# A Fourier neural operator on one core: two turns inside the pixel work, channels inside along h, two hidden buffers

**Profile.** The page is one execution under the profiler, slowest core; times in us unless marked ns, Lnnn a source line. Parts: engine busy times, 40 slices in busy tenths (PEclk is TensorE's granted clock), DMA queues, the critical chain, the costliest instruction groups (busy, mean ns, idle before and its releaser), DMA issues. The chain is left out here.

```text
span 6280.1 us, 120647 instructions
## 1 busy us (share of the span) xinstructions
PE 5188.4 (83%) x48958; PEld 3082.8 (49%) x48958; DVE 3442.5 (55%) x4681; ACT 3491.3 (56%) x5936; POOL 136.6 (2%) x21
## 2 busy tenths in 40 slices
PE   1888897788997789997689988499999995678576
PEld 0576671466772367773277773133333332256222
DVE  7666756777666776666866666500000003576655
ACT  2555657456646566446665547466666664345343
POOL 0000000100000000000000000000000000000000
PEclk9999999899999899999899999799999998899799
DMA  2000010000001100001000001100000000030000
GB/s 98 31 31 1 31 52 36 31 5 27 31 1 56 38 25 31 31 1 56 32 31 31 31 1 55 36 1 2 1 1 1 1 1 1 1 33 4 1 1 16
DMA packets 46368, 140.98 MB, mean 22 GB/s; under 512 B 38033, under 2 KB 40273, under 8 KB 41041
## 3 DMA queue, kind: packets, MB, share of 16 engines
q1 hardware_dynamic: 45840, 133.08, 6.0%
HBM read 127.36 MB, written 6.98 MB: 21 GB/s over the span
## 5 line engine op out<-in xcount | busy, mean ns | idle before, releaser
L1083 ACT ACTIVATE E<-att_ps 128x512 f32<-128x512 f32 x1278 | 750.3, 593 | 376.6 <-PE att_ps L1034 376.4
L514 PE MATMUL PS<-Z,conv_now 128*128 128x128 f32 x4096 | 805.3, 278 | 12.3 <-DVE Z L639 12.3
L515 PE MATMUL PS<-tab,ZW 96*128 96x128 f32 x4096 | 804.0, 278 | 0.0
L388 PE MATMUL PS<-SR,tab 128*128 128x512 f32 x1280 | 703.6, 636 | 118.9 <-ACT SR L576 89.9
L514 PEld LDWEIGHTS PS<-Z,conv_now 128*128 128x128 f32 x4096 | 667.0, 194 | 253.0 <-issue 218.4
L1034 PE MATMUL att_ps<-queries,XP 64*64 64x512 f32 x5112 | 723.6, 597 | 34.5 <-issue 32.2
L1046 PE MATMUL att_ps<-E,XB 64*64 64x512 f32 x5112 | 720.6, 605 | 18.7 <-ACT E L1083 11.7
L639 DVE SCALAR_TENSOR_TENSOR Z<-PS,vecs_now,SR 128x512 f32<-128x512 f32 x640 | 478.5, 748 | 412.7 <-ACT SR L580 412.7
L515 PEld LDWEIGHTS PS<-tab,ZW 96*128 96x128 f32 x4096 | 632.9, 194 | 0.0
L576 ACT ACTIVATE SR<-PS,vecs_now 128x512 f32<-128x512 f32 x640 | 435.7, 682 | 215.7 <-PE PS L515 192.0
L1098 DVE COPY sums_feature<-att_ps 128x512 f32<-128x512 f32 x18 | 12.4, 691 | 937.3 <-PE att_ps L1046 937.3
(11 more groups left out here) (248 smaller groups left out, 7291.2 us busy)
## 6 DMA issues: line engine op xcount, KB each, us to landing
WS<-in_spec SPq DMA_DIRECT2D x16, 4608.0 KB, 14.6
ZW<-in_pix SPq DMA_DIRECT2D x20, 2048.0 KB, 14.9
tpr<-in_tokprm SPq DMA_DIRECT2D x1, 2939.0 KB, 9.5
att<-XP SPq DMA_DIRECT2D x9, 256.0 KB, 4.0
mha_v<-att SPq DMA_DIRECT2D x8, 288.0 KB, 9.1
result<-H SPq DMA_DIRECT2D x1, 2240.0 KB, 12.0
hid<-in_txt SPq DMA_DIRECT2D x4, 308.0 KB, 3.9
hid<-Z SPq DMA_DIRECT2D x64, 16.0 KB
```

Source lines behind the costliest of these rows:

```text
L388: pe.matmul(PS[:, YB + v % VB, :], t("mean"), SQ[:, v % YB, :], start=True, stop=True).then_inc(var_done, 1)
L514: pe.matmul(block, conv[:, :], pixels(ZT, c)[:, HBLK * k:HBLK * k + HBLK, :], start=True, stop=False)
L515: mm = pe.matmul(block, TT[0:HBLK * KRI, g, 4 * j + k, :], table, start=False, stop=True)
L1083: act.activation(E[:, j % 4, :], ps[:, j % 4, :], ACT.Exp, accum_out=SUM[:, j, bass.ds(n, 1)]).then_inc(weighed, 1)
```

**Starting point.**

- median of three runs: 6293.59 us
- the profiled execution: its time, its span: 6281.86 us, 6280.1 us
- mean granted clock of TensorE: 0.932
- busy, share of the span: PE 83%, PEld 49%, DVE 55%, ACT 56%
- the operator's part of the span: about 0 to 3950 us
- table loads of ScalarE at the gelus of the norm (L568): 24, 1283 ns each
- one split of 512 pixels on DVE (L667, L669): three casts of 488, 424 and 423 ns, two subtractions of 690 and 689 ns
- DVE output of the MLP (L723): 751 ns

**Computes.**

```python
h = layer_norm(x @ fc0_w + fc0_b, ln0_g, ln0_b)
h = jnp.transpose(h, (0, 3, 1, 2))
for i in range(LAYERS):                                  # 4
    x1 = spectral_conv(h, w1, w2)                        # rfft2, 12 x 12 modes at two corners mixed by weights, irfft2
    x2 = jnp.einsum('bchw,oc->bohw', h, conv_w[i]) + conv_b[i][None, :, None, None]
    h = jnp.transpose(x1 + x2, (0, 2, 3, 1))
    h = layer_norm(h, ln_g[i], ln_b[i])
    if i < LAYERS - 1:
        h = gelu(h)
    h = jnp.transpose(h, (0, 3, 1, 2))
h = jnp.transpose(h, (0, 2, 3, 1))
h = gelu(h @ fc1_w + fc1_b)                              # 32 -> 128
h = gelu(h @ fc2_w + fc2_b)                              # 128 -> 64
return (h @ fc3_w + fc3_b)[..., 0]
```

**Change tried.** The gelus of eighths 4 and 5 move from the end of the norm to chunk 28, and their turns to chunk 30. The transform along h takes its columns as (mode, channel) instead of (channel, mode), and the transposes behind it read in the same order. In the MLP the hidden activations get two buffers in turn, in place of one, and TensorE's fc1 waits for each pair of images alone.

```diff
-        FINISH_AT = (20, 20, 20, 20, NCH + LAG - 1, NCH + LAG - 1, NCH + LAG - 1, NCH + LAG - 1)
-        TURN_AT = (18, 18, 18, 18, NCH, NCH, NCH, NCH)
+        FINISH_AT = (20, 20, 20, 20, 28, 28, NCH + LAG - 1, NCH + LAG - 1)
+        TURN_AT = (18, 18, 18, 18, 30, 30, NCH, NCH)
...
-        H1 = SQ[:, 0:4, :]
-        H2 = [RS[:, 0:2, :], RS[:, 2:4, :]]
+        H1 = [SR[:, 0:4, :], SR[:, 4:8, :]]
+        H2 = [SR[:, 8:10, :], YT0[:, :, :, :].rearrange("p y b x -> p (y b x)")[:, 2048:3072].rearrange("p (a n) -> p a n", n=CHUNK)]
...
-                                frm = U[side][rows, img, :, k0:k0 + 2 * HALF_KY - 1:2]
+                                frm = U[side][rows, img, :, k0:k0 + 2 * HALF_KY - 1:2].rearrange("p c k -> p k c")
...
-                        if i >= 1:
-                            pe.wait_ge(fc1_act, 2 * (b + i))
                         for im in range(TILE_IMG):
+                            if i >= 1 and im % 2 == 0:
+                                pe.wait_ge(fc1_act, 2 * (b + i) - 1 + im // 2)
...
-                                mm = pe.matmul(PS[64 * s:64 * s + 64, 4 + pair, :], q("fc2"), H1[:, 2 * pair + s, :], start=True, stop=True)
+                                mm = pe.matmul(PS[64 * s:64 * s + 64, 4 + pair, :], q("fc2"), H1[k % 2][:, 2 * pair + s, :], start=True, stop=True)
...
-                            if i >= 1:
-                                act.wait_ge(fc2_mm, 2 * (b + i - 1) + pair + 1)
-                            act.activation(H1[:, 2 * pair:2 * pair + 2, :], PS[:, 2 * pair:2 * pair + 2, :], ACT.Gelu, bias=q("fc1b")).then_inc(fc1_act, 1)
+                            if i >= 2:
+                                act.wait_ge(fc2_mm, 2 * (b + i - 2) + pair + 1)
+                            act.activation(H1[i % 2][:, 2 * pair:2 * pair + 2, :], PS[:, 2 * pair:2 * pair + 2, :], ACT.Gelu, bias=q("fc1b")).then_inc(fc1_act, 1)
...
-                                frm = PS[:, BANKS[half][2 * pair + g], 0:2 * HALF_KY * CH].rearrange("p (b c k) -> p b k c", b=2, c=CH)
+                                frm = PS[:, BANKS[half][2 * pair + g], 0:2 * HALF_KY * CH].rearrange("p (b k c) -> p b k c", b=2, c=CH)
```

**Estimate beforehand.** VectorE was to bound all three stages: its transposes along h, its splits in the MLP, its path after the pixel work. 6294 - 168 - 80 + 53 = 6099 us; predicted 6100 us, range 6030 to 6200.

**Effect.** Run time went down by 2.8%.

The changed kernel takes 6115.19 us (median, 6113.24 to 6117.52) beside 6295.57 us of the kernel before on the same chip: ratio 0.9716, 95% interval 0.969 to 0.9742, some 180 us less. The profiled execution has a span of 6113.8 us at a mean granted clock of 0.921 (before 6280.1 us, 0.932).

The account below looks back on a forecast made before the run.

Parts of the forecast that it names:

- Along h, forecast 168 us saved: Transform along h: contiguous reads double the matmul rate, VectorE's transposes then bind; 10.5 us saved in each of 16 layers.
- the price of strided reads: Matmuls along h: 504 ns instead of some 333 ns, put down to moving reads stepping 512 bytes between neighbouring columns.
- The rival: Whole kernel: free strided reads, row halves not overlapping, splits taking the MLP gain, stall staying; 6345 us; chance of slower 0.04.
- Pixel MLP, forecast 80 us saved: Pixel MLP: two buffers end ScalarE's 1.31 us waits, VectorE's splits then bind; 20 us saved for each of four groups.
- VectorE's splits of the next group's pixels would end last: Pixel MLP from the eighth step on: 32 splits of about 2.7 us and thirteen outputs, some 97 us, bind.
- forecast 3.4 us: Pixel MLP: ScalarE's step, freed by two buffers, falls from 4.44 us to about 3.4 us.
- Moved gelus, forecast 53 us lost: End of the norm: ScalarE stops at chunk 28, VectorE starves and turns late; 3.3 us lost in each of 16 norms.
- two more table loads in each of 16 norms: Norm, chunk 28: two more table loads, 1.28 us each, stop ScalarE along with two gelus (4 us).

**Why the prediction was right, and which size was off.**

The main cause of the gain is how TensorE reads its moving operand in the transform along h. Before, neighbouring columns lay 512 bytes apart; with the channels inside they lie side by side. With this order alone the kernel took 6124.15 us, 172 us less than before; the whole change brought 180 us.

- **Along h, forecast 168 us saved.** The prediction read the excess of a 192-column matmul record (504 ns, where its neighbours of 128 and 512 columns put it at about 333) as the price of strided reads, and let VectorE's transposes take over as the limit. The records fell to 330 ns and the transposes of a layer from 18.7 to 8.2 us, 10.5 us in each of 16 layers. A kernel that read in the new order but kept PSUM in the old one still saved 165 us: neither TensorE's writes nor VectorE's reads made the gain. The rival, that the reads cost nothing and the two row halves only failed to overlap, falls by the trace of the kernel before: the two halves start 7 ns apart, with a new pair every 328 ns, and every 162 ns after the change. The clock was full before and after (0.99 and 1.00).
- **Pixel MLP, forecast 80 us saved.** Alone, two hidden buffers saved 75 us, and one MLP of the whole change fell from 147.1 to 129.3 us, 18 us where 20 were forecast. That VectorE's splits of the next group's pixels would end last is so: in the first group of the changed kernel VectorE ran without a wait to the end, 7 us after ScalarE's last gelu, the next group's first matmul waited 4.19 us for the last split, and splits begun four steps earlier took about 15 us more off. The size that was off, though the sum does not hang on it, is the step that ScalarE and TensorE could reach without the splits: forecast 3.4 us, measured 3.73 us. The prediction had nothing for a wait on the second layer's output buffers: in every second step ScalarE waits 1.06 us until the third layer's matmuls have read the buffer that its next gelu overwrites. Hence the splits bound by 4 to 5 us a group only; by an estimate from the 32 steps, a step of 3.4 us would have left some fifteen.
- **Moved gelus, forecast 53 us lost.** Alone, at chunk 28 and with their turns at chunk 30, they cost 59 us. The reason was in the main as forecast: two gelus and two table loads stop ScalarE, VectorE waits 6.67 us for the next root that it scales with, and the two turns (VectorE's transposes of what these gelus wrote) come after that wait, when VectorE has no slack. The last turn ended 3.4 to 4.3 us later in the norms with gelu. With the turns moved into the wait (chunk 26) the loss was 28 us. One reading was wrong: the prediction counted two more table loads in each of 16 norms. Four of these, the first of each group, apply scale and shift and load no table for it; VectorE waits only 3.79 us there, yet the last turn still ended 3.9 us later: in the first norm of the kernel before VectorE had no idle time there that the wait could replace. That the same price held in these norms was luck.

The single parts add up: -172 - 75 + 59 = -188 us, and the ratios multiply to 0.9728 x 0.9882 x 1.0101 = 0.9710, within the interval of the whole change, 0.969 to 0.9742. The two gaining parts hid a loss: the change is faster in spite of its moved gelus, not by them.

**What to carry to other kernels.**

When a matmul's records are longer than other shapes of the same type let expect, and the clock is full, look at the step between its moving columns; here the order of an access pattern was worth 2.7% of the kernel and cost nothing. Work moved from the end of a stage into its middle helps only if the engine that ends the stage can do its share there; of the two places tried here for the turns both lost. Ask what that engine does while the moved work blocks its supplier. After taking a wait away, list what every engine has to do in the stage and every buffer that it writes into, as two engines were within 7 us of each other here.

**What was not expected of the hardware.**

The order in PSUM hardly mattered: the two orders are 7 us of 6124 us apart. With a step of 24 bytes between written fp32 columns the matmuls took 332 ns, as with neighbouring ones (332 ns), and VectorE's transposes 550 ns against 549 ns.

The Trainium skill, page "SBUF — State Buffer", section "Door 1: The DMA port swizzle", says that PSUM access that is not contiguous slows matmuls significantly. These two runs don't agree with that for fp32 at 24 bytes. What the same place says of SBUF, a penalty for accesses that go to a new 16-byte line each time, does agree with 504 against 332 ns at 512 bytes.

The moved gelus also left TensorE waiting at the end of the norm: with them alone its idle time before the norm's 512-column matmuls (L388) rose from 118.9 to 167.0 us. In ten microseconds there, from 8 us after the square of chunk 28 on, the mean granted clock was 0.76 (726 to 736 us of the kernel after), between the levels of 1.2 and 2.4 GHz, beside 0.83 (745 to 755 us) before. The 512-column records lengthened from 636 to 658 ns on average, and to 659 ns with the moved gelus alone.
